# Transformer layers on one core: deviations by one centering product copied out by ScalarE, and another order of the four engines' work in a step

### What is the reference?

```python
def attn_layer(x, Wqkv, qs, ksc, Wo):
    q, k, v = split(x @ Wqkv, 3)            # 16 heads of 64
    q = l2norm(q) * qs
    k = l2norm(k) * ksc
    q = q * cos * scale + rotate_half(q) * sin * scale
    k = k * cos / scale + rotate_half(k) * sin / scale
    out = local_attention(q, k, v)          # windows of 32, each sees the one before too
    return out @ Wo

def ffn_layer(x, g, bln, W1, b1, W2, b2):
    mu = x.mean(-1, keepdims=True)
    var = ((x - mu) ** 2).mean(-1, keepdims=True)
    xn = (x - mu) / jnp.sqrt(var + 1e-05) * g + bln
    hg = xn @ W1 + b1
    a, gate = jnp.split(hg, 2, -1)
    return a * jax.nn.gelu(gate, approximate=False) @ W2 + b2

for i in range(6):
    x = attn_layer(shift_tokens(x), Wqkv[i], q_scale[i], k_scale[i], Wo[i]) + x
    x = ffn_layer(shift_tokens(x), ln_g[i], ln_b[i], W1[i], b1[i], W2[i], b2[i]) + x
```

### What does the change do?

The matrix of 1/128 becomes the identity less 1/128 (center1), set up once by GpSimd. Its product with the aligned residual gives the deviations themselves in tb, and ScalarE copies them to dev where VectorE subtracted. ScalarE squares them with a scale of the square root of 1/128, so that the variance product takes a column of ones. The rest moves pieces within a step on all four engines: on TensorE the projection's second half ahead of the first raw unit, raw units 1 to 7 later, the FFN's output product ahead of the weighted values, the variances ahead of raw unit 6; on the others the lists are adapted.

```diff
--- before.py
+++ after.py
@@ -687,7 +687,7 @@
         dg = sb("dg", [P, TT, P])
         t1 = sb("t1", [P, T])
         xn = sb("xn", [P, T])
-        mean1 = sb("mean1", [P, P])
+        center1 = sb("center1", [P, P])
         ones = sb("ones", [P, P])
         gl = sb("gl", [P, 2, T])
         hid = sb("hid", [P, FC, T])
@@ -699,7 +699,7 @@
         tb = ctx.enter_context(nc.psum_tensor("tb", [P, 2, 512], F32))
 
         const_in, wo_in, ffn_in = sem("constants_loaded"), sem("wo_loaded"), sem("ffn_weights_loaded")
-        cleared, wmask_ready = sem("cleared"), sem("wmask_ready")
+        cleared, wmask_ready, center_set = sem("cleared"), sem("wmask_ready"), sem("center_set")
         v_step, p_step = sem("vector_step"), sem("pool_step")
         w_high, w_low, rot_ready = sem("w_high"), sem("w_low"), sem("rot_ready")
         xs_ready, raw_ready, squared, turned, added, norm_done = (
@@ -833,8 +833,10 @@
         @block.gpsimd
         def _(pool):
             step_p = Steps(pool, p_step)
-            nc.gpsimd.memset(mean1[:], 1.0 / D)
             nc.gpsimd.memset(ones[:], 1.0)
+            nc.gpsimd.memset(center1[:], -1.0 / D).then_inc(center_set, 1)
+            pool.wait_ge(center_set, 1)
+            nc.gpsimd.tensor_tensor(center1[:], center1[:], idf[:], ALU.add)
             nc.gpsimd.memset(V[0:WIN, 0, :, :], 0.0)
             nc.gpsimd.memset(V[:, 1, :, HD:VW], 1.0)
             nc.gpsimd.memset(V[:, 3, :, HD:VW], 1.0)
@@ -900,19 +902,19 @@
                     apply_norms(n-1, 1, F)
                     apply_norms(n-1, 2, F)
                     apply_norms(n-1, 3, F)
-                    apply_norms(n-1, 4, F)
                 if F:
                     add_turned(n, 0)
                     add_turned(n, 1)
                 if A:
+                    apply_norms(n-1, 4, F)
                     apply_norms(n-1, 5, F)
                     apply_norms(n-1, 6, F)
                 if F:
                     add_turned(n, 2)
+                if A:
+                    apply_norms(n-1, 7, F)
+                if F:
                     add_turned(n, 3)
-                if A:
-                    apply_norms(n-1, 7, F)
-                if F:
                     add_turned(n, 4)
                 if later:
                     for k in range(3, WPARTS):
@@ -998,14 +1000,19 @@
             def align(t, bt):
 
                 act.wait_ge(residual, t + 1)
-                need(act, dev_ready, t)
+                need(act, mean_ready, t)
                 nc.scalar.activation(xf[0:64, :], X[0:64, bt, 1:1 + T], ACT.Copy)
                 nc.scalar.activation(xf[64:P, :], X[64:P, bt, 0:T], ACT.Copy).then_inc(xf_ready, 1)
+
+            def deviate(t):
+                need(act, xn_ready, t)
+                act.wait_ge(mean_ready, t + 1)
+                nc.scalar.activation(dev[:], tb[:, 1, 0:T], ACT.Copy).then_inc(dev_ready, 1)
 
             def square_dev(t):
                 act.wait_ge(dev_ready, t + 1)
                 need(act, var_ready, t)
-                nc.scalar.activation(dsq[:], dev[:], ACT.Square).then_inc(dsq_ready, 1)
+                nc.scalar.activation(dsq[:], dev[:], ACT.Square, scale=D ** -0.5).then_inc(dsq_ready, 1)
 
             def gelu(r, j):
                 if j == 0:
@@ -1021,58 +1028,60 @@
                         split_high(0, k)
                 later = first is not None and not (isinstance(first, int) and first == 0)
                 bt = (b + B - 2) % B
-                if A:
-                    copy_values(a, 2)
                 if C:
                     copy_oT(t, 0)
                     copy_oT(t, 1)
+                if A:
+                    copy_values(a, 2)
+                if C:
                     copy_oT(t, 2)
                     copy_oT(t, 3)
+                if A:
+                    copy_values(a, 3)
+                if E:
+                    diagonals(r, n)
                 if F:
                     square(n, 0)
                     square(n, 1)
-                if E:
-                    diagonals(r, n)
                 if A:
                     copy_qk(a, 0)
-                    copy_values(a, 3)
-                if F:
-                    square(n, 2)
-                if A:
-                    copy_qk(a, 1)
-                if F:
-                    square(n, 3)
                 if E:
                     gelu(r, 0)
                 if A:
-                    copy_qk(a, 2)
+                    copy_qk(a, 1)
                 if E:
                     gelu(r, 1)
-                if A:
+                if F:
+                    square(n, 2)
+                if A:
+                    copy_qk(a, 2)
                     copy_qk(a, 3)
+                if F:
+                    square(n, 3)
                 if E:
                     gelu(r, 2)
                 if C:
                     align(t, bt)
-                if A:
-                    copy_qk(a, 4)
-                if F:
-                    square(n, 4)
                 if later:
                     split_high(first, 3)
                 if A:
                     probs(a, 0)
+                    copy_qk(a, 4)
                     copy_qk(a, 5)
                 if F:
-                    square(n, 5)
+                    square(n, 4)
                 if A:
                     probs(a, 1)
                     copy_pT(a, 0)
                     copy_qk(a, 6)
                     copy_qk(a, 7)
+                if F:
+                    square(n, 5)
+                if A:
                     copy_pT(a, 1)
-                if F:
-                    square(n, 6)
+                if C:
+                    deviate(t)
+                    square_dev(t)
                 if later:
                     split_high(first, 4)
                     split_high(first, 5)
@@ -1081,14 +1090,15 @@
                         split_high(following, k)
                 if A:
                     probs(a, 2)
+                    copy_pT(a, 2)
+                if F:
+                    square(n, 6)
+                if A:
                     probs(a, 3)
-                    copy_pT(a, 2)
                     copy_pT(a, 3)
-                if C:
-                    square_dev(t)
-                if F:
+                if F:
+                    copy_values(n, 0)
                     square(n, 7)
-                    copy_values(n, 0)
                     copy_values(n, 1)
 
             walk_layers(act, step)
@@ -1167,13 +1177,9 @@
                 dve.wait_ge(y_ready, t + 1)
                 nc.vector.tensor_tensor(X[:, bt, 1:1 + T], X[:, bt, 1:1 + T], tb[:, 1, 0:T], ALU.add).then_inc(residual, 1)
 
-            def deviate(t):
-                dve.wait_ge(xf_ready, t + 1)
-                dve.wait_ge(mean_ready, t + 1)
-                nc.vector.tensor_tensor(dev[:], xf[:], tb[:, 1, 0:T], ALU.subtract).then_inc(dev_ready, 1)
-
             def norm_x(r):
                 dve.wait_ge(ffn_in, 16 * FFN_PARTS * layers_begun(r + 1))
+                dve.wait_ge(dev_ready, r + 1)
                 dve.wait_ge(rs_ready, r + 1)
                 step_e.then_wait(nc.vector.tensor_tensor(t1[:], dev[:], tb[:, 0, 0:T], ALU.mult))
                 nc.vector.tensor_scalar(xn[:], t1[:], fpar[:, 0:1], fpar[:, 1:2], ALU.mult, ALU.add).then_inc(xn_ready, 1)
@@ -1198,51 +1204,50 @@
                 if first is not None:
                     scale_rotation(first, 0)
                     scale_rotation(first, 1)
+                if C:
+                    add_attention(t, bt)
+                if E:
+                    norm_x(r)
                 if F:
                     rotate(n, 0)
                     rotate(n, 1)
                 if E:
-                    norm_x(r)
+                    gate(r, 0)
                 if F:
                     sum_squares(n, 0)
-                if C:
-                    add_attention(t, bt)
-                if F:
-                    rotate(n, 2)
-                if E:
-                    gate(r, 0)
-                if F:
-                    sum_squares(n, 2)
-                    rotate(n, 3)
                 if E:
                     gate(r, 1)
+                if F:
+                    rotate(n, 2)
+                    rotate(n, 3)
+                if A:
+                    center(a, 0)
+                if E:
                     gate(r, 2)
                 if A:
-                    center(a, 0)
                     center(a, 1)
                 if F:
                     rotate(n, 4)
-                if C:
-                    deviate(t)
-                if F:
-                    sum_squares(n, 4)
+                    sum_squares(n, 2)
                     rotate(n, 5)
                 if A:
                     take_o(a, 0)
-                    center(a, 2)
-                    center(a, 3)
-                    take_o(a, 1)
-                if F:
-                    rotate(n, 6)
                 if E:
                     add_ffn(r, br)
                 if A:
+                    center(a, 2)
```

(147 more changed lines are left out.)

### What did one profiled run look like?

The page is one execution under the profiler, slowest core; times in us unless marked ns, Lnnn a source line. Parts: engine busy times, 40 slices in busy tenths (PEclk is TensorE's granted clock), DMA queues, the critical chain, the costliest instruction groups (busy, mean ns, idle before and its releaser), DMA issues. The chain is left out here.

```text
span 2144.5 us, 84773 instructions
## 1 busy us (share of the span) xinstructions
PE 1825.7 (85%) x33929; PEld 1442.9 (67%) x33929; DVE 1649.2 (77%) x3079; ACT 1312.1 (61%) x2485; POOL 1111.5 (52%) x1423
## 2 busy tenths in 40 slices
PE   4988860788998999999999999999999999999983
PEld 3555540567776777777777777777777777777762
DVE  6889874777787878787777878788778787878754
ACT  3667651356666666666666766666666666666651
POOL 3000001764667565666565766567665667565620
PEclk8688785799999999999999999999999999999997
DMA  2000001110101110102010111010210101010100
GB/s 66 13 20 29 29 33 42 48 37 19 35 18 35 60 44 17 35 17 74 28 35 17 35 57 46 17 35 21 70 40 23 35 17 45 28 35 17 35 19 20
DMA packets 27860, 72.25 MB, mean 34 GB/s; under 512 B 7139, under 2 KB 12686, under 8 KB 27022
## 3 DMA queue, kind: packets, MB, share of 16 engines
q1 hardware_dynamic: 25726, 70.29, 11.0%
q10 hardware_dynamic: 2064, 1.05, 0.2%
HBM read 21.22 MB, written 5.37 MB: 12 GB/s over the span
## 5 line engine op out<-in xcount | busy, mean ns | idle before, releaser
L1128 DVE TENSOR_TENSOR cs<-rawb,rots 128x1024 f32<-128x1024 f32 x384 | 462.7, 1216 | 158.0 <-ACT sq L939 158.0
L875 POOL TENSOR_TENSOR part<-cs 128x256 f32<-128x256 f32 x384 | 283.6, 739 | 467.4 <-DVE cs L1128 467.4
L884 POOL TENSOR_TENSOR part<-part,nrm 128x512 f32<-128x512 f32 x384 | 391.6, 1046 | 9.9 <-DVE nrm L106 2.9
L939 ACT ACTIVATE sq<-rawb 128x512 f32<-128x512 f32 x384 | 232.5, 605 | 158.1 <-PE rawb L1292 155.0
L876 POOL TENSOR_TENSOR part<-cs 128x256 f32<-128x256 f32 x384 | 281.4, 733 | 0.0
L1132 DVE TENSOR_REDUCE nrm<-sq 128x16 f32<-128x1024 f32 x192 | 232.5, 1211 | 33.7 <-ACT sq L939 33.7
L960 ACT ACTIVATE pr<-pr 128x512 f32<-128x512 f32 x192 | 121.0, 630 | 184.0 <-DVE pr L1154 183.5
L1316 PE MATMUL wide<-idf,part 128*128 128x128 f32 x1536 | 225.4, 275 | 1.8 <-POOL part L884 1.8
L1290 PE MATMUL rawb<-wh,xh 128*128 128x512 f32 x384 | 181.2, 472 | 49.3 <-POOL xl L859 30.2
L1316 PEld LDWEIGHTS wide<-idf,part 128*128 128x128 f32 x1536 | 181.8, 141 | 29.5 <-POOL part L884 2.3
L948 ACT ACTIVATE qT<-wide 128x512 f32<-128x512 f32 x192 | 115.0, 599 | 123.2 <-PE wide L1316 123.2
(11 more groups left out here) (211 smaller groups left out, 3959.0 us busy)
## 6 DMA issues: line engine op xcount, KB each, us to landing
V<-V SPq DMA_DIRECT2D x96, 390.0 KB, 4.0
stage<-w_qkv_dram SPq DMA_DIRECT2D x6, 1536.0 KB, 8.9
V<-V SPq DMA_DIRECT2D x48, 130.0 KB, 3.6
scratch<-g_osb SPq DMA_DIRECT2D x8, 512.0 KB, 2.8
wo<-w_o_dram SPq DMA_DIRECT2D x6, 512.0 KB, 9.0
w<-w_dram SPq DMA_DIRECT2D x6, 384.0 KB, 3.0
w<-w_dram SPq DMA_DIRECT2D x6, 192.0 KB, 2.9
g_oc<-scratch SPq DMA_DIRECT2D x32, 32.0 KB
```

Source lines behind the costliest of these rows:

```text
L875: nc.gpsimd.tensor_tensor(dst[:, :, 0, :], c[:, :, 0, :], s[:, :, 1, :], ALU.add)
L884: nc.gpsimd.tensor_tensor(p3, p3, nrm[:, 2, UH * u:UH * u + UH].unsqueeze(2).to_broadcast([P, UH, HD]), ALU.mult).then_inc(scaled, 1)
L939: nc.scalar.activation(sq[:, u % RING, :], rawb[:, u % 2, :], ACT.Square).then_inc(squared, 1)
L1128: nc.vector.tensor_tensor(dst, src, tab, ALU.mult).then_inc(turned, 1)
```

### What were the times without the change?

| | |
|---|---|
| time, median of 3 | 2152.06 us (2150.28 to 2159.03) |
| the profiled execution, its own time | 2146.33 us |
| its span from first to last instruction | 2144.5 us |
| TensorE matmuls busy | 1825.7 us, 85% |
| TensorE weight loads busy | 1442.9 us, 67% |
| VectorE busy | 1649.2 us, 77% |
| ScalarE busy | 1312.1 us, 61% |
| GpSimd busy | 1111.5 us, 52% |
| mean granted clock of TensorE | 0.944 |

### What was predicted before the run?

TensorE bounds the steps; of 2.70 us of waits a step half comes back, net 1.2 to 1.3 us times 50, about 60 us: 2152 - 60 = 2092 us, 8 times in 10 between 2045 and 2142.

### Did it help?

Run time went down by 5.8%.

| | before | changed |
|---|---|---|
| time, median | 2151.63 us (2150.28 to 2159.03) | 2028.28 us (2019.82 to 2038.95) |
| ratio to before | | 0.9423, 95% interval 0.9373 to 0.9473 |
| span of the profiled execution | 2144.5 us | 2018.0 us |

A forecast was written before the change was run, and what follows sets the result against it.

The forecast's parts named there:

- first statement: Deviations in each step: moving the 0.41 us subtraction from VectorE to ScalarE as a copy is alone worth almost nothing.
- The waits it named: TensorE's waits for xl 0.62, the gate 0.53, first exponentials 1.15, last copy 0.40 us: 2.70 us a step to win.
- The table load of 1.28 us: ScalarE, ahead of the 0.63 us first exponential: the load can run while VectorE still centers.
- half of the 2.70 comes back: Each step: ScalarE's longer chains and later last rotation and roots return half of the 2.70 us won.
- The costs that it named: ScalarE's longer chains, and last rotation and roots behind the last take of o: half of 2.70 us a step back.
- Longer chains on ScalarE: Raw squares behind the gelus, a copy behind the exponentials: part of the half of 2.70 us a step coming back.
- The rival: Raw units and scores wait some 3.2 us a step where 2.70 are won: 25 us more, 2177 us; slower 0.13.

### Why the forecast had the direction right and the size wrong

**The main cause.** The kernel became 123 us faster (ratio 0.9423) because the new order takes TensorE's waits out of each step: over 43 steps, TensorE's idle time fell from 2.82 to 0.70 us a step, and the mean step from 35.19 to 32.57 us, with the same matmuls. The order alone, with the deviations still subtracted on VectorE, ran in 2024.5 us (0.9416); the centering product alone, in the old order, in 2148.5 us (0.9995, interval 0.9978 to 1.0011). The forecast's first statement, that moving a 0.41 us operation between two engines that don't bound the step is worth almost nothing, held.

**The waits it named.** The forecast listed four waits of TensorE's matmuls, 2.70 us a step: for xl ahead of the first raw unit (0.62), for the gate ahead of the third hidden block (0.53), for the first exponentials (1.15), for the last copies ahead of the weighted values (0.40). All four are gone from the 43 steps. The table load of 1.28 us now runs before the centered scores arrive (load from 939.04, exponential at 940.93 us), as forecast, and the FFN's output product stands in the place of the wait for the copies. The Trainium skill, in "ScalarE: Activation LUTs", section "What ACT_TABLE_LOAD costs", gives about 1283 ns for a load; the trace agrees with 1.28 us.

**The step that failed: "half of the 2.70 comes back".** This term was a guess, not read from rows, and it was mis-sized. What came as a new wait of matmuls in the changed kernel is 0.31 us a step over 43 steps (0.42 in the five steps read first), not 1.35. It is the wait for xn, which the forecast did not name. The costs that it named are real, but they fall on engines with slack: the last rotation and the roots do stand later, and GpSimd's xl is ready 5.04 us after the first transpose of o where it was 4.56 us; but the first raw unit now starts at 5.71 us, so TensorE never sees it. The margin is narrow: where TensorE had waited for xl, it started 0.39 us behind xl's end, and now 0.67, so about 0.3 us are to spare. With only the projection's second half put back behind the first raw unit, TensorE waited 1.12 us a step for xl and the kernel took 2090 us: half the gain gone. Longer chains on ScalarE (raw squares behind the gelus) cost TensorE nothing that the trace shows. A slip in the sum is small beside this: half of 2.70 is 1.35, and the forecast went on with 1.2 to 1.3; with 1.35 it would have come to about 65 us instead of 60.

**What the sum missed on the other side.** The forecast took TensorE's idle time for all that can be won. Of the 2.62 us that the mean step lost over 43 steps, idle time between matmuls is 2.12 us (2.82 less 0.70); the other 0.50 us is busy time that shrank (32.37 to 31.87), although the matmuls are the same. The ends of matmuls in a profile are modelled, and a matmul that starts behind a pause is shown longer than one in a row (0.48 against 0.38 us in the hidden blocks), so part of a wait can stand as busy time. That this is what shrank is argued, not shown. The weight loads' waits are no measure of it: for the exponentials they fell by 1.7 us a step, where the matmuls' own wait fell by 1.15.

**What did come back, and where.** The one new wait of TensorE that recurs is that for xn, in two kinds. In the first step of each layer, 34.2 us or more instead of 32.0, TensorE waits 1.6 to 1.8 us for it: VectorE makes the two scaled rotation tables (0.67 and 0.97 us) ahead of the residual and norm_x, which now stand first in its list. Before, that step cost only 0.6 to 0.8 us more than the others, except in the second layer (39.9 us, and 39.3 now). In the changed kernel:

```profile
896.65 0.67 DVE L1123 TENSOR_TENSOR rots<-rotb,qks 128x256 f32<-128x256 f32 x1 [0.90 <-DVE nrm L106]
897.53 0.97 DVE L1123 TENSOR_TENSOR rots<-rotb,qks 128x256 f32<-128x256 f32 x1 [0.22 <-DVE rots L1123]
...
899.49 1.06 DVE L1185 TENSOR_SCALAR xn<-t,fpar 128x256 f32<-128x256 f32 x1
...
900.69 0.67 PE L1420 MATMUL tb<-xn,w 128*128 128x256 f32 x2 [1.77 <-DVE xn L1185]
```

In 13 more of the 48 steps xn took more than 0.6 us, mostly 1.2, instead of 0.41; TensorE then waits about 0.4 us for it, and the step takes 32.6 us.

**Why halves of the change say less than the whole.** The new order up to the first scores alone won 52 us, the one from there on 39 us; together that is 91 us, and the whole order won 125. The halves cover each other: the new end of the step makes xl later by 0.5 us, and alone it lengthened the next step's start by 0.5 us (TensorE's wait for xl 1.08 instead of 0.62 us); the early projection hides this. The new start alone had xn slow in 38 of 48 steps, which left the stretch up to the first scores at 14.1 instead of 13.6 us (14.11 us in its steps with a slow xn, 13.59 in the others); in the whole order it was slow in 18 (12 with the subtraction kept). The early projection by itself, in the old lists, even made the kernel slower, 2178.9 us (1.0134): the spreading product then came before ScalarE's diagonals and waited 1.26 us, where 0.62 were saved.

**The rival.** That rotations behind norm_x and squares behind the gelus would starve the raw units (2177 us) did not happen: TensorE shows no wait for the squares or rotations ahead of a raw unit, of 0.15 us or more, in any of the 43 steps.

### What carries over to other kernels?

When the waits of the bounding engine are filled by moving its own pieces, ask of each moved cost whether it reaches that engine again at all: a delay of 0.5 us on GpSimd was free here because the piece that needed it had moved later by more. An order is one object over all engines: moving TensorE's projection without moving ScalarE's diagonals turned a gain into a loss of 1.3%, and halves of the order did not add up to the whole. To size what there is to win, don't take the idle time between the matmuls for the whole: here another 0.5 us a step went out of their busy time. Put a number on what comes back only from the slack of the piece that would wait.

### What did the runs show of the hardware?

A multiply-add of VectorE from SBUF to SBUF (128x256, f32) takes 0.41 us or up to 1.3 us, depending on when it starts against GpSimd's tensor operations. In the changed kernel, a step with the short one and a step with the long one:

```profile
931.92 0.41 DVE L1185 TENSOR_SCALAR xn<-t,fpar 128x256 f32<-128x256 f32 x1
...
963.88 1.24 DVE L1185 TENSOR_SCALAR xn<-t,fpar 128x256 f32<-128x256 f32 x1
```

In the first, GpSimd's running multiplication ended 0.21 us after VectorE's start, and the next one took 1.15 us instead of 1.04; in the second it ended 0.09 us after the start, the next one followed at once in 1.04 us, and VectorE's instruction ended 0.15 us behind that one. Over all eight kernels run here xn took over 0.6 us in 218 steps, and in every one of them it ended 0.15 us (0.147 to 0.158) after an operation of GpSimd that was running at its start or began at most 0.13 us after it. Where the running operation ended less than about 0.16 us after xn's start, the next one went first, and xn took up to 1.3 us; where it ended 0.17 to 0.27 us after it, xn took 0.41 us; where it ran longer, xn took what was left of it and 0.15 us more. So a few hundredths of a microsecond decide who waits. The Trainium skill, in "SBUF — State Buffer", section "Who interferes with whom", says that VectorE in a 2-port mode, which tensor_scalar can enter, and GpSimd take a shared port pair for a whole instruction while the other blocks; the trace agrees, by the ends 0.15 us apart. That xn is in such a mode, or why 0.15 us remain, is not shown here, and no run took GpSimd's operations away from it.

The same shows in the roots, short operations of VectorE on 128x66 elements. One that no operation of GpSimd overlaps takes 0.23 us in both kernels. Before, 126 of 138 were overlapped, nearly all by a short cast for xh, and took 0.34 us in the mean; in the new order 82 are overlapped by the longer subtraction for xl, and take 0.65 us. The group of three of them, before and then changed (busy us, mean ns):

```profile
L105 DVE SCALAR_TENSOR_TENSOR nrm<-nrm 128x66 f32<-128x66 f32 (+2 forms) x150 | 47.7, 318 | 5.2
```

```profile
L105 DVE SCALAR_TENSOR_TENSOR nrm<-nrm 128x66 f32<-128x66 f32 (+2 forms) x150 | 70.0, 466 | 5.2
```

They grew by half, 22 us over the kernel. All the operations on nrm together take 48 us more and xn 9 us more, where the subtraction had taken 20; this is most of why VectorE is busy longer with fewer instructions. Of TensorE's waits in the 43 steps only the one for xn is new and recurs, so the longer roots show in none.
